# Row maxima from 64 rows of the array for each head, both heads side by side

### Which function is being tuned?

```python
xn = layernorm(x)                       # x: 8 x 1024 x 256
proj = xn @ W_in.T + b_in               # 16 heads, KD = VD = 64
q, k = rope(q, sin, cos), rope(k, sin, cos)
att = einsum('bhqd,bhkd->bhqk', q, k) / sqrt(64)
att = softmax(where(causal_mask, att, -inf))
y = einsum('bhqk,bhkd->bhqd', att, v)
return x + (y @ W_out.T + b_out) + ffn(xn)   # ffn: sigmoid gate times squared-relu branch, with a token shift
```

### What was edited?

The product of a chunk of maxima used all 128 rows: both parts of q with the rounded part of k. Now it uses 64 rows, the rounded parts of q and k alone. For head 1, q's pieces are laid out rotated by two, so that its rounded parts lie on rows 64 to 127, and head 0's lie on rows 0 to 63. An event now takes the same chunk of both heads: two products on the two halves of the array's rows, into the two banks of one PSUM tensor, one signal to VectorE, and one plain reduction over both banks or two masked ones. The pair waits for all earlier reductions, the first pair of a unit for the operands of both heads, and the 24 events of a unit become 12, spread anew over the steps.

```diff
 TILES = tiles_of_unit()
 STEPS = len(TILES) // 2
 
-CHUNKS = [(h, t, lo) for h in range(2) for t in range(NT) for lo in range(0, P * (t + 1), HALF)]
+CHUNKS = [(t, lo) for t in range(NT) for lo in range(0, P * (t + 1), HALF)]
 
 
 class Event:
...
 FFN_BESIDE = {NP - 3: 2, NP - 2: 3}
 
 
-MAX_COUNT = (0, 0, 1, 1, 3, 3, 1, 4, 4, 4, 3, 0)
+MAX_COUNT = (0, 0, 1, 1, 2, 1, 1, 2, 1, 2, 1, 0)
 assert sum(MAX_COUNT) == len(CHUNKS)
 
 
...
     ev += proj(1, 0) + [half_("rope", 1, 0), half_("radd", 1, 0), v(1)] + weights_of(1) + [("ffs", dict(f=0)), ("ffx", dict(f=0))]
     ev += [half_("hi", 1, 0), half_("lo", 1, 0), ("operands", dict(u=0))]
     ev += [v(2), ("bo", {})] + proj(0, 1) + [half_("rope", 0, 1), half_("radd", 0, 1)]
-    ev += [("ffk", dict(f=0)), ("ffr", dict(f=0))] + mx(0, 6)
+    ev += [("ffk", dict(f=0)), ("ffr", dict(f=0))] + mx(0, 3)
     ev += [half_("hi", 0, 1), half_("lo", 0, 1), ("xb", {})]
-    ev += proj(1, 1)[:1] + mx(6, 8) + proj(1, 1)[1:] + [half_("rope", 1, 1), half_("radd", 1, 1)] + mx(8, 12)
+    ev += proj(1, 1)[:1] + mx(3, 4) + proj(1, 1)[1:] + [half_("rope", 1, 1), half_("radd", 1, 1)] + mx(4, 6)
     ev += weights_of(2) + [("ffs", dict(f=1)), ("ffx", dict(f=1)), half_("hi", 1, 1), half_("lo", 1, 1)]
-    ev += mx(12, 14) + [("ffv", dict(f=0))] + mx(14, 18) + [v(3), ("ffk", dict(f=1)), ("wvload", dict(u=2)), ("wv", dict(u=2))]
-    ev += mx(18, len(CHUNKS))
+    ev += mx(6, 7) + [("ffv", dict(f=0))] + mx(7, 9) + [v(3), ("ffk", dict(f=1)), ("wvload", dict(u=2)), ("wv", dict(u=2))]
+    ev += mx(9, len(CHUNKS))
     ev += [("mt", dict(u=0)), ("ffr", dict(f=1)), ("ffv", dict(f=1)), ("exptable", {})]
     return ev
 
...
         "norm": dict(y_ready=1),
         "oproj": dict(o_added=1),
         "store": dict(stored=16),
-        "max": dict(max_scores=1, max_done=1),
+        "max": dict(max_scores=1, max_done=2 if f.get("idx") is not None and CHUNKS[f["idx"]][0] * P + P - CHUNKS[f["idx"]][1] <= HALF else 1),
         "mt": dict(max_joined=1, mrow_copied=1, mrow_ready=16),
         "xload": {f"x_loaded_{f.get('half')}": 16},
         "ln": dict(ln_chain=3, ln_var=1, ln_std=1, xn_ready=1),
...
         g_ps = [ctx.enter_context(nc.psum_tensor(f"g_ps{i}", [P, HALF], F32)) for i in range(2)]
         st_ps = [ctx.enter_context(nc.psum_tensor(f"st_ps{i}", [P, HALF], F32)) for i in range(2)]
         y_ps = [ctx.enter_context(nc.psum_tensor(f"y_ps{i}", [P, HALF], F32)) for i in range(2)]
-        m_ps = [ctx.enter_context(nc.psum_tensor(f"m_ps{i}", [P, HALF], F32)) for i in range(2)]
+        m_ps = ctx.enter_context(nc.psum_tensor("m_ps", [P, 2, HALF], F32))
 
         S = {n: sem(n) for n in sorted(events[-1].counted_with)}
         (acc_done, act_ready, bo_ready, exp_done, ff_added, ff_gated, ff_mixed, ff_scaled, g_ready, hi_ready,
...
 
             def do_max(e):
 
-                h, t, lo = CHUNKS[e.idx]
+                t, lo = CHUNKS[e.idx]
                 s = e.u % 2
 
-                if (h, t, lo) == (0, 0, 0):
+                if e.idx == 0:
                     pe.wait_ge(operands_h0, e.before("operands_h0"))
-                elif (h, t, lo) == (1, 0, 0):
                     pe.wait_ge(operands_h1, e.before("operands_h1"))
 
-                pe.wait_ge(max_done, at_least(e.counted["max_done"] - 1))
-                m = m_ps[e.idx % 2]
+                pe.wait_ge(max_done, at_least(e.counted["max_done"]))
                 width = max(min(P * (t + 1) - lo, HALF), 256)
-                mm(m[:, 0:width], q1[s][:, h, P * t:P * t + P], k1[s][:, h, lo:lo + width], start=True, stop=True)\
-                    .then_inc(max_scores, 1)
+                for h in range(2):
+                    rows = slice(KD * h, KD * h + KD)
+                    ins = mm(m_ps[:, h, 0:width], q1[s][rows, h, P * t:P * t + P], k1[s][rows, h, lo:lo + width], start=True, stop=True)
+                ins.then_inc(max_scores, 1)
 
             def do_mt(e):
 
...
                 dve.wait_ge(max_scores, e.after("max_scores"))
 
                 dve.wait_ge(g_ready, at_least(e.row_max_free))
-                h, t, lo = CHUNKS[e.idx]
-                into = row_max[:, h, t:t + 1] if lo == 0 else row_max_far[:, h, t - NT // 2:t - NT // 2 + 1]
+                t, lo = CHUNKS[e.idx]
+                far = lo > 0
                 width = min(P * (t + 1) - lo, HALF)
                 if P * (t + 1) - lo <= HALF:
 
-                    dve.wait_ge(max_done, at_least(e.counted["max_done"] - 1))
-                    ins = nc.vector.tensor_tensor_reduce(
-                        out=masked[:, e.idx % 2, 0:width], in0=m_ps[e.idx % 2][:, 0:width], in1=mask_b[:, HALF - width:HALF], scale=1.0,
-                        scalar=MASKED, op0=ALU.add, op1=ALU.max, accum_out=into)
+                    for h in range(2):
+                        into = row_max_far[:, h, t - NT // 2:t - NT // 2 + 1] if far else row_max[:, h, t:t + 1]
+                        dve.wait_ge(max_done, at_least(e.counted["max_done"] - 1 + h))
+                        nc.vector.tensor_tensor_reduce(
+                            out=masked[:, h, 0:width], in0=m_ps[:, h, 0:width], in1=mask_b[:, HALF - width:HALF], scale=1.0,
+                            scalar=MASKED, op0=ALU.add, op1=ALU.max, accum_out=into).then_inc(max_done, 1)
                 else:
-                    ins = nc.vector.tensor_reduce(into, m_ps[e.idx % 2][:, 0:width], AX.X, ALU.max)
-                ins.then_inc(max_done, 1)
+                    nc.vector.tensor_reduce(row_max[:, :, t], m_ps[:, :, :], AX.X, ALU.max).then_inc(max_done, 1)
 
             def do_mt(e):
 
...
                     q_rows, k_rows = (slice(base + 32 * h, base + 32 * h + 32) for base in (0, KD))
                     for part in range(4):
                         at = slice(32 * part, 32 * part + 32)
-                        dma(q1[s][at, h, :].bitcast(F32), parts[q_rows, part, :].bitcast(F32)).then_inc(laid_out, 16)
+                        q_part = (part + 2 * h) % 4
+                        dma(q1[s][at, h, :].bitcast(F32), parts[q_rows, q_part, :].bitcast(F32)).then_inc(laid_out, 16)
                         dma(k1[s][at, h, :].bitcast(F32), parts[k_rows, part % 2, :].bitcast(F32)).then_inc(laid_out, 16)
                 if e.u > 0:
                     lay_out_corrections(sp.dma_start, s, operands_lo)
```

### Where does the old version spend its time?

The page is one execution under the profiler, slowest core; times in us unless marked ns, Lnnn a source line. Parts: engine busy times, 40 slices in busy tenths (PEclk is TensorE's granted clock), DMA queues, the critical chain, the costliest instruction groups (busy, mean ns, idle before and its releaser), DMA issues.

```text
span 439.1 us, 5983 instructions; the slowest of 8 cores (433.2 to 439.1 us)
## 1 busy us (share of the span) xinstructions
PE 374.6 (85%) x1672; PEld 232.1 (53%) x1672; DVE 241.2 (55%) x534; ACT 164.1 (37%) x317; POOL 258.9 (59%) x352
## 2 busy tenths in 40 slices
PE   1288467799979997899899979998999989989975
PEld 1168345576446644664566446645675646644442
DVE  5466278317744775277737752777477745551121
ACT  1413220243334333532353335333645363534411
POOL 4022900237785678457855785578567866665680
PEclk9998877899999999999999999999999999998996
DMA  7700940093009500840085008400830084000011
GB/s 205 215 25 4 233 100 0 14 210 90 1 18 206 114 1 3 194 118 0 10 194 134 2 0 199 114 1 19 188 86 0 0 188 102 1 2 1 0 49 48
DMA packets 17776, 33.89 MB, mean 77 GB/s; under 512 B 4176, under 2 KB 11344, under 8 KB 17744
## 3 DMA queue, kind: packets, MB, share of 16 engines
q1 hardware_dynamic: 17360, 32.47, 30.8%
q0 software_dynamic: 384, 1.05, 1.1%
HBM read 7.22 MB, written 1.05 MB: 19 GB/s over the span
## 4 chain that ended last, share of the span: by engine, by line
PE 48%; POOL 18%; issue 14%; DVE 6%; SPq 5%; ACT 4%; DMA 3%; POOLq 1%; ACTq 0%; DVEq 0%
POOL acc L893 13%; PE y_ps L523 9%; PE g_ps L452 7%; PE m_ps L483 6%; PE st_ps L507 6%; PE st_ps L508 5%; PE g_ps L542 4%; PE g_ps L531 4%; PE g_ps L466 4%; POOL p_sb L878 3%; SPq L937 2%; ACT p_sb L654 2%; POOL rope L869 2%; DMA w_raw<-wqk 1%; PE g_ps L559 1%
## 5 line engine op out<-in xcount | busy, mean ns | idle before, releaser
L893 POOL TENSOR_TENSOR acc<-acc,p_sb 128x512 f32<-128x512 f32 (+3 forms) x160 | 160.0, 1023 | 31.1 <-PE y_ps L523 24.4
L654 ACT ACTIVATE p_sb<-st_ps 128x512 f32<-128x512 f32 (+3 forms) x160 | 71.0, 468 | 151.1 <-POOL acc L893 80.6
L483 PE MATMUL m_ps<-k,q 128*128 128x512 f32 (+1 forms) x192 | 81.4, 439 | 17.1 <-DVE row_max L807 9.9
L803 DVE CUSTOM_DVE_ANT_0 masked<-m_ps,mask_b 128x128 bf16<-128x128 f32 (+3 forms) x128 | 61.3, 487 | 44.5 <-PE m_ps L483 44.5
L507 PE MATMUL st_ps<-q,k 128*128 128x512 f32 (+1 forms) x192 | 70.4, 371 | 9.3 <-ACT p_sb L654 4.3
L483 PEld LDWEIGHTS m_ps<-k,q 128*128 128x128 f32 x192 | 36.9, 193 | 73.9 <-issue 28.8
L523 PE MATMUL y_ps<-p_sb,v 128*64 128x512 f32 (+3 forms) x320 | 68.2, 488 | 7.8 <-ACT p_sb L654 5.1
L508 PE MATMUL st_ps<-q,k 65*128 65x512 f32 (+1 forms) x192 | 66.1, 349 | 0.0
L878 POOL TENSOR_SCALAR_AFFINE_SELECT p_sb<-p_sb 128x128 f32<-128x128 f32 x112 | 35.8, 325 | 43.3 <-ACT p_sb L654 42.6
L807 DVE TENSOR_REDUCE row_max<-m_ps 128x1 f32<-128x512 f32 x64 | 44.0, 688 | 24.1 <-PE m_ps L483 23.0
L507 PEld LDWEIGHTS st_ps<-q,k 128*128 128x128 f32 x192 | 36.3, 189 | 35.3 <-issue 16.1
(11 more groups left out here) (81 smaller groups left out, 486.1 us busy)
## 6 DMA issues: line engine op xcount, KB each, us to landing
q<-parts SPq DMA_DIRECT2D x92, 128.0 KB, 2.4
k<-parts SPq DMA_DIRECT2D x92, 128.0 KB, 2.4
w_raw<-wqk SPq DMA_DIRECT2D x8, 256.0 KB, 3.8
out_acc<-x SPq DMA_DIRECT2D x2, 512.0 KB, 5.3
wo_sb<-wo SPq DMA_DIRECT2D x1, 1024.0 KB, 10.6
wv_raw<-wv SPq DMA_DIRECT2D x4, 256.0 KB, 4.8
out<-out_acc SPq DMA_DIRECT2D x4, 256.0 KB, 2.2
cos_sb<-cos_t SPq DMA_DIRECT2D x1, 512.0 KB, 7.6
```

The costliest lines, as they stand in the source:

```text
L483: mm(m[:, 0:width], q1[s][:, h, P * t:P * t + P], k1[s][:, h, lo:lo + width], start=True, stop=True)\
L654: A(probs(e), st_ps[e.n % 2][:, c0:HALF], ACT.Exp, scale=SCALE).then_inc(exp_done, 1)
L803: ins = nc.vector.tensor_tensor_reduce(out=masked[:, e.idx % 2, 0:width], in0=m_ps[e.idx % 2][:, 0:width], in1=mask_b[:, HALF - width:HALF ...
L893: tt(a, a, probs(e), ALU.add).then_inc(acc_done, 1)
```

### What were the times without the change?

| what | value |
|---|---|
| time, median of 3 runs (range) | 438.69 us (438.01 to 442.09) |
| profiled execution: span of the slowest core | 439.1 us |
| spans of the eight cores | 433.2 to 439.1 us |
| TensorE busy | 374.6 us (85%) |
| VectorE busy | 241.2 us (55%) |
| ScalarE busy | 164.1 us (37%) |
| GpSimd busy | 258.9 us (59%) |
| products of the maxima (m_ps, L483) | 192, 81.4 us busy |
| masked reductions (L803) | 61.3 us busy |
| plain reductions (L807) | 64, 44.0 us busy |

### What happened to the run time?

Slower: a run takes 13.5% more time than it did.

The changed kernel takes 502.75 us (median of 4 runs, 495.77 to 510.94) and the kernel before 438.35 us beside it (437.60 to 442.09): a ratio of 1.1355, with a 95% interval of 1.1289 to 1.1421. The prediction was 448.5 us.

A forecast was written before the change was run, and what follows sets the result against it. In each of seven units TensorE bounds the first stretch, then GpSimd's sums set the pace. Terms 13 + 2.5 + 3 - 8 = +10 us gave 448.5 us, range 440 to 457 us, 75% slower by over 1%.

The forecast's parts named there:

- The wait for head 1: First pair of a unit needs both heads' operands: TensorE stands 2.2 us in six of seven units, 13 us.
- The 2.2 us of one unit: One unit's first maximum product ran at 184.87 us; head 1's last copy lands at 187.1 us, so TensorE stands 2.2 us.
- the 2.5 us of the sum: At the start, head 1's last copy lands 4.8 us after the first product; 2.5 us kept, as VectorE had other waits.
- what GpSimd would wait for (3 us): Ten chunks instead of eight ahead of VectorE's second rotary pass, for which GpSimd waits: 0.4 us a unit, 3 us.
- The array time saved: Half the maxima's array time, 13 of 26 us on the chain; taken as 8 us, since VectorE's reductions stay.
- The way to the other side: Head 1's wait made up later in the unit, at GpSimd's pace, with array savings and fewer waits: about 432 us; 10% faster.

### Why was the prediction wrong?

The direction was right and the size far off: 10 us slower was forecast, 64 us were measured by the medians and 60 us by the runs that can be compared.

**Main cause.** The change makes TensorE wait, in stretches where TensorE is itself what everything waits for, and most of the longer waits are followed by some microseconds at the lower clock of 1.2 GHz. The largest single part is the wait of a unit's first maximum product for the operands of both heads. Put alone into the kernel before, this one wait took it from 440.6 to 474.5 us (ratio 1.0773), 34 us. Taken out of the changed kernel, by copying first what the maxima read, it brought the time from 499 to 468 us, 31 of the 60 us, with a single run of 468.35 us on the one side. Pairs, waits and schedule of the change with products on all 128 rows gave 53 of the 60 us (ratio 1.1213).

Where the time goes is seen when each kernel's span is split into the time of the first scores and, from there on, TensorE's idle time, what the low clock took out of its busy time, and the work that is left at full clock. Each number is the middle one over the cores of one profiled execution, in us, worked out from the trace; the ends of matmuls are modelled there, so the split is an estimate.

| kernel | first scores | idle | low clock | work at full clock |
|---|---|---|---|---|
| before | 89.3 | 29.0 | 2.9 | 313.4 |
| changed | 96.8 | 56.3 | 35.5 | 303.2 |
| changed, products on 128 rows | 97.3 | 60.6 | 20.9 | 306.9 |
| changed, what the maxima read copied first (six cores) | 93.1 | 42.0 | 23.1 | 304.8 |
| the same, one pair moved from step 6 to step 5 | 91.4 | 43.0 | 15.9 | 309.3 |
| before, with the wait for both heads | 92.9 | 47.8 | 14.1 | 311.9 |
| before, products on 64 rows | 92.6 | 15.9 | 10.1 | 343.6 |
| before, products on 65 rows | 90.0 | 27.2 | 8.0 | 312.5 |

**The wait for head 1, forecast as 13 us over six units plus 2.5 us at the start.** The mechanism was right, the size was not. The 2.2 us of one unit stood for all; in the changed kernel the waits of six units were 2.22 to 4.87 us and 20.7 us in sum, and in the kernel with the wait alone seven waits were 2.15 to 4.61 us and 22.1 us in sum. They are longer where TensorE comes to the product earlier against the copies: in the third unit before it came 0.2 us after the last copy for head 1 was issued, in the changed kernel it was free 1.4 us ahead of that issue (206.70 and 208.11 us). At the start the first pair ran 6.8 us later, at 60.77 instead of 53.96 us, and the first scores came 7.5 us later on the middle core and 9.8 us on the slowest, against the 2.5 us of the sum.

**The clock, not in the sum at all.** Before, it was at 2.4 GHz from 96 to 393 us. After 3.89 us of idle TensorE it was at 1.2 GHz, and six matmuls of the projection took 2.56 us instead of 1.39 us. In the kernel with the wait alone the mean clock of 0.95 over 297 us is worth 15 us; in the changed kernel 0.88 over 360 us is worth 43 us on the slowest core, and some 33 us more than before on the middle one. This is the largest term that the sum left out. The length of a wait alone does not decide it: waits of 2.20 to 2.64 us left the clock at 1.00 on one core, and waits of 1.64 us lowered it. The Trainium skill, page "TensorE: Matmul & The Clock Gate", Part 1, has 1.2 GHz as the clock of an idle or cold array and 2.4 GHz as that of a busy one; the traces of both kernels agree with the two levels, 0.50 and 1.00.

**The ring of pairs, left out.** With both PSUM buffers in one pair, a pair waits until VectorE has reduced all of the pair before. In step 7 of a unit's twelve this stood behind four rotary operations of VectorE: 1.64 us of idle TensorE in five of seven units, and again the low clock. The prediction looked at VectorE only for what GpSimd would wait for (3 us). How much of the 60 us this is, isn't shown: with what the maxima read copied first, moving one pair from step 6 to step 5 took the wait of step 7 away in five units, but the time fell only from 468.35 to 463.41 us, and TensorE's idle time did not fall (42.0 and 43.0 us), as other waits came or stayed.

**The array time saved, forecast as 8 us.** It did come, and was lost several times over. TensorE's work at full clock fell from 313.4 to 303.2 us. The halves run side by side: a pair of 512 columns is busy for 0.50 us, as long as one product. The Trainium skill says the same in Part 3 of that page (packed tiles take about one matmul's time plus some ns for each), and the trace agrees. But little of the saving hangs on the half array: with the same pairs on all 128 rows the work was 306.9 us already, so that 6.5 us came from putting two products together and 4 us from the 64 rows. The 8 us were near in size by a different way than the one forecast. What the 64 rows took is more: they cost the changed kernel 15 us more in low clock than 128 rows did (35.5 and 20.9 us), and the time is 6 us longer with them (ratio 1.1355 against 1.1213). A single 64-row product between products of the whole array is worse off, as its weight load is not hidden: one of 384 columns cost 0.27 us more than with 65 rows. With 64 rows alone, and no pair and no wait added, the kernel before took 474.8 us; with 65 rows, 442.6 us.

**The way to the other side, that the wait would be made up because GpSimd sets the pace later in the unit,** did not happen: GpSimd's sums fell from 13% of the chain to 3%, while TensorE rose from 48% to 58% and VectorE from 6% to 13%.

**What stays open.** The kernel without the wait for head 1 and without the one of step 7 is still 24 us over the one before. By the table, 14 us of this is idle time, 13 us the low clock and 2 us the start, less 4 us of array time, but no run shows what each would be without the others. Some of the low clock in it comes with no wait of 1 us or more ahead (twice in its first unit, on every core), and that goes for the kernels before with 64 and 65 rows too. Why the clock fell on some cores of a run and not on others, and why it fell more with 64 rows than with 128, isn't settled.

### What carries over to other kernels?

Before two products are packed into one array, ask what each of them alone was waiting for: a pair starts with the later of its operands and frees its buffers with the later of its readers, so copy first what the pair reads, and keep the pairs clear of the reader's long jobs. A second pair's worth of buffers might do the same and was not tried. Price a wait of TensorE by its length and again by the slower matmuls behind it, with a row at the lower clock. One half-array product among whole-array ones exposes its weight load, and using one row more than half can be faster than using half. When one wait is taken away, look at the idle time of the whole span: another may have taken its place.

### What did the runs show of the hardware?

- A weight load for 64 rows was not hidden under a whole-array matmul (load 0.33 us after that matmul's start, 0.27 us lost on one product); a load for 65 or 128 rows was, at the start of the matmul ahead. The Trainium skill, on the same page in Part 3, has a load pulled ahead of matmuls in flight when its row group doesn't conflict with theirs or when it goes to the background weight buffer. The trace agrees in that loads for 65 rows ran under matmuls on the same rows; the 64-row load did not, and no run here shows why.
- Two products of 512 columns on the two halves of the array's rows took 0.44 us to the start of the next matmul, the same two on all rows 0.66 us.
- The clock went to 0.50 behind a wait of 1.64 us in the kernel with 64-row products, and behind one of 1.71 us in a kernel that has none. Waits of 0.82 us, and others of 1.52 and 1.53 us, left it at 1.00 in the kernel before, and so did one of 2.51 us in the kernel with the wait alone.
- With 64-row products it also fell with no wait: TensorE was busy 3.00 of 3.00 us at 108 us and 2.99 at 111 us, and the clock was 0.66 at 114 us and 0.50 from 117 us to about 139 us. In that run it was 0.92 over 314 us on one core and 1.00 on another; with 65 rows it was 0.97 to 0.99 from 96 to 400 us, with one stretch of some 14 us at 0.50 on three cores, and with the unchanged kernel 1.00 from 96 to 393 us.
